# First normalisation, offset filter and corner table of a two-layer network: two stages made one

**Profile.** One profiled execution on the slowest core, in us unless ns is written; L12 is line 12 of the kernel. 1 busy time (PEld: TensorE's weight loads), 2 busy tenths in 40 slices (PEclk: granted clock), 3 DMA queues, 4 the chain that ended last, 5 costly groups with the idle time before them and its releaser, 6 DMA issues. The chain is left out here.

```text
span 7352.2 us, 97504 instructions
## 1 busy us (share of the span) xinstructions
PE 5220.0 (71%) x22750; PEld 3177.5 (43%) x22750; DVE 5419.5 (74%) x10543; ACT 4493.3 (61%) x11843; POOL 4856.3 (66%) x4603
## 2 busy tenths in 40 slices
PE   4766766767667666776666776676889957757758
PEld 4544444434444444443443443333544425626634
DVE  3677777777777777777777777773879989989951
ACT  1666666666666666666666666775347759959820
POOL 1777777777777777777777777772049946927900
PEclk9999999998999999999999999888999978978968
DMA  6787878878788788887887878885100012222235
GB/s 178 224 250 235 250 238 247 249 235 250 238 246 250 235 250 247 239 249 238 248 249 236 250 237 245 294 279 182 32 21 32 32 43 70 103 94 86 99 125 185
DMA packets 588813, 1414.01 MB, mean 192 GB/s; under 512 B 94115, under 2 KB 258224, under 8 KB 583856
## 3 DMA queue, kind: packets, MB, share of 16 engines
q0 software_dynamic: 308224, 1006.95, 45.8%
q1 hardware_dynamic: 277938, 398.67, 16.2%
q10 hardware_dynamic: 2304, 4.20, 0.2%
HBM read 1323.02 MB, written 85.86 MB: 192 GB/s over the span
## 5 line engine op out<-in xcount | busy, mean ns | idle before, releaser
L722 POOL DMA_INDIRECT st_corners<-corner_table,df_rows x3840 | 3649.3, 950 | 1249.6 <-issue 1049.2
L1144 ACT ACTIVATE st_corners<-st_corners,df_share 128x128 f32<-128x128 f32 x3840 | 1225.7, 390 | 1570.6 <-DMA st_corners<-corner_table,df_rows 1521.9
L1024 PE MATMUL df_acc_ps<-df_turned,df_tapw 128*128 128x512 f32 x3840 | 2001.6, 647 | 32.0 <-DMA df_tapw<-in_tap_w_dram 28.7
L1013 PE MATMUL df_turn_ps<-main_ident,df_sampled 128*128 128x128 f32 x3840 | 646.3, 294 | 1441.0 <-DVE df_sampled L768 1386.7
L1013 PEld LDWEIGHTS df_turn_ps<-main_ident,df_sampled 128*128 128x128 f32 x3840 | 445.8, 149 | 2220.7 <-issue 2106.3
L763 DVE TENSOR_TENSOR st_corners<-st_corners,df_part_ps 128x512 f32<-128x512 f32 x960 | 660.5, 688 | 864.6 <-ACT df_part_ps L1144 852.3
L1144 ACT ACTIVATE df_part_ps<-st_corners,df_share 128x128 f32<-128x128 f32 x3840 | 1178.8, 351 | 31.2 <-DVE df_sampled L768 30.3
L1001 PE MATMUL df_conv_ps<-st_ow,df_patch 128*128 128x147 f32 (+1 forms) x6272 | 993.7, 306 | 0.0
L1024 PEld LDWEIGHTS df_acc_ps<-df_turned,df_tapw 128*128 128x128 f32 x3840 | 737.7, 210 | 568.5 <-issue 535.6
L1001 PEld LDWEIGHTS df_conv_ps<-st_ow,df_patch 128*128 128x128 f32 x6272 | 895.4, 201 | 8.8 <-issue 7.8
L752 DVE TENSOR_TENSOR st_corners<-st_corners,df_weight_ps 128x512 f32<-128x512 f32 x960 | 657.6, 685 | 284.3 <-DMA st_corners<-corner_table,df_rows 279.3
(11 more groups left out here) (367 smaller groups left out, 5708.2 us busy)
## 6 DMA issues: line engine op xcount, KB each, us to landing
df_tapw<-in_tap_w_dram SPq DMA_DIRECT2D x962, 128.0 KB
sc_c_row<-c SPq DMA_DIRECT2D x128, 512.0 KB, 3.7
st_corners<-corner_table,df_rows POOLq DMA_INDIRECT x3840
y_b<-df_y SPq DMA_DIRECT2D x128, 256.0 KB, 5.3
l1f_w<-in_w_dram SPq DMA_DIRECT2D x32, 1024.0 KB, 6.9
corner_table<-st_corners SPq DMA_DIRECT2D x16, 1024.0 KB
fu_spare<-y_b SPq DMA_DIRECT2D x64, 256.0 KB, 5.5
f_y_in<-y_b SPq DMA_DIRECT2D x64, 256.0 KB, 6.0
```

The costliest lines, as they stand in the source:

```text
L722: nc.gpsimd.indirect_dma_start(corners[slot][:, j].rearrange("p v c -> p (v c)"), None, table, bass.IndirectOffsetOnAxis(ap=rows[slot][:, ...
L1013: t = nc.tensor.transpose(turn_ps[pair][:, j * TILE:(j + 1) * TILE], sampled[pair][:, j, :], ident[:])
L1024: m = nc.tensor.matmul(acc_ps[:, h, :], tapw[pair][:, h * P:(h + 1) * P], turned_sb[pair][:], start=first, stop=last, skip_group_check=not ...
L1144: nc.scalar.activation(dst, src, ACT.Copy, scale=share[slot][:, j - VT, v:v + 1]).then_inc(weighed_a, 1)
```

**Starting point.**

| | us |
|---|---|
| median of 3 runs (lowest, highest) | 7337.28 (7335.67, 7344.59) |
| the profiled execution | 7353.96 |
| its span | 7352.2 |
| busy PE, DVE, ACT, POOL | 5220.0, 5419.5, 4493.3, 4856.3 |

**Computes.**

```
xn = _ln_c(x)                     # normalised over the channels of each pixel
for each branch (k = 7, 3, 1, 1):
    offset = conv2d(xn, off_w, off_b)          # 2*k*k values for each pixel
    mask   = 2 * sigmoid(conv2d(xn, mod_w, mod_b))
    for each of the k*k taps:
        py, px = pixel + tap + offset          # a position between pixels
        sample = the 4 corners around it, weighed bilinearly, times mask
    y = sum over taps of reg_w[tap] . sample   # 256 outputs
```

**Modification.** It does five things.

1. Stage 1 has eight input buffers. ScalarE issues eight loads at once, then one for each group that has been transposed. The loops are unrolled. VectorE writes its result straight into `tok`, and GpSimd copies nothing.
2. The offset filter of group 0 runs in stage 1: its first half in seven parts between the transposes of groups 1 to 7, its second half in those of groups 8 to 14, with ScalarE's shifted copies taken from the padded image two at a time. Sorting and the sigmoid follow there too. The weights are issued when the second buffer has landed, and TensorE waits for them in group 1.
3. Each image has a table and a semaphore of its own, and each is written in two parts (after 4 and 8 groups), all of it in stage 1, in DMAs of 0.5 MB. Image 1's `tok` shares its memory with the output buffers `y`. GpSimd waits for image 1's table at group 8, ScalarE at the first store.
4. Stage 2 starts with the tap loads, the strip of group 1, the copy of the padded images and the constants. In group 0 SyncE issues eight more tap loads before it waits for the strip of group 2.
5. VectorE makes group 0's positions, indices and the four lists first, then factors and weights, then the image sums.

```diff
 # table_writer
-    def image(b):
+    def image(b, part):
+        count = TILES // B // TABLE_PARTS
         for r in range(2):
-            src = tok[r * W:(r + 1) * W, b * (TILES // B):(b + 1) * (TILES // B), :]
+            src = t.tok[b][r * W:(r + 1) * W, part * count:(part + 1) * count, :]
...
 # image_norm, SyncE
-            sp.dma_start(t.ow[:, :, :, 0:c3], d["ow4"]).then_inc(t.loaded, 16)
+            sp.wait_ge(x_loaded[1], 16)
+            sp.dma_start(t.ow[:, :, :, 0:C3], d["ow4"]).then_inc(t.loaded, 16)
...
-            sp.wait_ge(kept, 2 + GPB)
-            image(0)
+            for b in range(B):
+                for part in range(TABLE_PARTS):
+                    sp.wait_ge(normed, b * GPB + (part + 1) * (GPB // TABLE_PARTS))
+                    image(b, part)
 # image_norm, TensorE
+            turn(0)
+            for g in range(GROUPS):
+                if g + 1 < GROUPS:
+                    turn(g + 1)
+                if g == CONV_FROM[0]:
+                    pe.wait_ge(constant, 2)
+                    pe.wait_ge(t.loaded, 16 * OFFSET_LOADS)
+                for half in range(2):
+                    if 0 <= g - CONV_FROM[half] < PARTS:
+                        convolve(nc, pe, t, 0, half, g - CONV_FROM[half], PARTS)
+                turn_back(g)
 # image_norm, ScalarE
+            for g in range(RING):
+                load(g)
+            act.wait_ge(constant, 1)
+            for g in range(GROUPS):
+                root(g)
+                if g + RING < GROUPS:
+                    act.wait_ge(turned, g + 1)
+                    load(g + RING)
...
+                if g >= 1:
+                    put_back(g - 1)
+                if g == CONV_FROM[1]:
+                    sort(nc, act, t, 0, 0)
+                if g in SHIFTS:
...
+                    shift_rows(nc, t, fu.xpad[:, 0, row:row + HALF_ROWS, :], shifts)
+            sort(nc, act, t, 0, 1)
+            put_back(GROUPS - 1)
 # deformable, SyncE
-            sp.dma_start(strip[:], fu.xpad[:, 0, 0:STRIP_ROWS, :]).then_inc(strip_loaded, 16)
+            for tap in range(LAG):
+                load_tap(0, tap, tap)
+            sp.dma_start(strip[:], fu.xpad[:, 0, ROWS:ROWS + STRIP_ROWS, :]).then_inc(strip_loaded, 16)
             for b in range(B):
                 sp.dma_start(xp_dram[:, b], fu.xpad[:, b]).then_inc(padded_out, 16)
-            image(1)
...
-            sp.wait_ge(padded_out, 16 * B)
-            sp.wait_ge(averaged, 1)
-            sp.wait_ge(strip_free, 1)
-            load_strip(0, 1)
-            for tap in range(LAG):
-                load_tap(0, tap, tap)
 # deformable, GpSimd
+                if g == GPB and isinstance(tap, int) and tap == 0:
+                    pool.wait_ge(t.written[1], 16 * TABLE_PUTS)
...
-            pool.wait_ge(t.written, 16 * (BORDER_PUTS + B * IMAGE_PUTS))
+            pool.wait_ge(t.written[0], 16 * TABLE_PUTS)
 # deformable, VectorE, after clearing
+            dve.wait_ge(t.loaded, 16 * OFFSET_LOADS)
+            positions(0)
+            indices(0, 0)
+            dve.wait_ge(index_ready, 1)
+            dve.sem_inc(summed, SLOTS)
+            for slot in range(SLOTS):
+                list_rows(0, slot, slot)
+            factors(0)
+            weights(0, 0)
+            for tap in range(2):
+                deal(0, tap, tap)
...
-            dve.wait_ge(loaded, 16 * OFFSET_LOADS)
-            positions(0)
-            indices(0, 0)
-            factors(0)
-            weights(0, 0)
-            dve.wait_ge(index_ready, 1)
-            for slot in range(SLOTS):
-                list_rows(0, slot, slot)
...
 # deformable, TensorE
-            for c, half in ((0, 0), (0, 1), (1, 0)):
-                convolve(c, half, 0, 1)
+            convolve(nc, pe, t, 1, 0, 0, 1)
 # deformable, ScalarE
-            stage(0, 0)
-            sort(0, 0)
-            stage(0, 1)
-            sort(0, 1)
             stage(1, 0)
             group_loop(act, unit, after)
```

More of the change, by code:

```diff
@@ L251, in _, with table_writer @@
                 act.wait_ge(chan_free, 2 + GROUPS)
[L254 to L261, removed]
+TABLE_PARTS = 2
+def table_writer(sp, tables, t):
+    quads = [tables[b].rearrange("(y x) (v h c) -> y x v h c", y=QSIDE, v=2, h=2) for b in range(B)]
     def borders(zeros):
@@ L288, with convolve @@
-IMAGE_PUTS = 8
+TABLE_PUTS = 4 + 8 * TABLE_PARTS
 STRIP_ROWS = SPAN // W + 2 * HALO
 HALF_ROWS = STRIP_ROWS - SPAN // W // 2
-def image_norm(nc, ident, d, table, t, fu):
+SORTS = 3
+CONV_TAPS = sorted(((ky, kx) for kx in range(KMAX) for ky in range(KMAX)), key=lambda t: t == (HALO, HALO))
+C3, C1 = 3 * TAPS_OF[0], 3 * (TAPS_OF[0] + TAPS_OF[1])
+OFFSET_LOADS = 9
+def convolve(nc, pe, t, c, half, part, parts):
+    work = [None, *CONV_TAPS]
+    share = -(-len(work) // parts)
+    for tap in work[part * share:(part + 1) * share]:
+        if tap is None:
+            pe.wait_ge(t.patched, KMAX * (2 * c + half) + 1)
+            if c > 0 or half > 0:
+                pe.wait_ge(t.sorted_out, (c * TPG + 2 * half) * SORTS)
+            for second in range(2):
+                nc.tensor.matmul(t.conv_ps[:, second, 0:COLS], t.ones[:], t.bias[:], start=second == 0,
+                                 stop=False, skip_group_check=second > 0)
+            continue
+        ky, kx = tap
+        middle = tap == (HALO, HALO)
+        inner = 2 <= ky <= 4 and 2 <= kx <= 4
+        n = COLS if middle else C1 if inner else C3
+        if ky == 0:
+            pe.wait_ge(t.patched, KMAX * (2 * c + half) + kx + 1)
+        for second in (1, 0):
+            closes = middle and second == 0
+            row = ky + 2 * second
+            m = nc.tensor.matmul(t.conv_ps[:, second, 0:n], t.patch[:, kx, row * W:(row + 2) * W],
+                                 t.ow[:, ky, kx, 0:n], start=False, stop=closes, skip_group_check=not closes)
+            if middle:
+                m.then_inc(t.convolved, 1)
@@ L298, in image_norm @@
+def image_norm(nc, ident, d, tables, t, fu):
     x_dram, eps = d["x"], 1e-6
+    RING = 8
+    PARTS = 7
+    CONV_FROM = (1, 1 + PARTS)
+    SHIFTS = {CONV_FROM[half] + i: (half, range(2 * i, min(2 * i + 2, KMAX))) for half in range(2) for i in range(4)}
     with ExitStack() as ctx:
@@ L372, in _ @@
         @block.vector
         def _(dve):
[L374 to L400, removed]
@@ L405, in _ @@
             nc.gpsimd.memset(fu.xpad, 0.0).then_inc(cleared, 1)
[L406 to L412, removed]
+            pool.wait_ge(cleared, 2)
         @block.scalar
         def _(act):
-            def load(b, gl, s):
-                at = slice(gl * SPAN, (gl + 1) * SPAN) if isinstance(gl, int) else bass.ds(gl * SPAN, SPAN)
-                nc.scalar.dma_start(x_in[s][:], x_dram[b, :, at]).then_inc(x_loaded[s], 16)
@@ L635, in _ @@
         def _(sp):
-            _, image = table_writer(sp, table, t.tok, t.written)
             def load_strip(b, gl):
@@ L977, in _ @@
             pe.sem_inc(multiplied, 4)
-            def convolve(c, half, part, parts):
-                work = [None, *conv_taps]
-                share = -(-len(work) // parts)
-                for tap in work[part * share:(part + 1) * share]:
-                    if tap is None:
-                        pe.wait_ge(patched, KMAX * (2 * c + half) + 1)
-                        if c > 0 or half > 0:
-                            pe.wait_ge(sorted_out, (c * TPG + 2 * half) * SORTS)
-                        for second in range(2):
-                            nc.tensor.matmul(conv_ps[:, second, 0:COLS], ones[:], bias_sb[:], start=second == 0,
-                                             stop=False, skip_group_check=second > 0)
-                        continue
-                    ky, kx = tap
-                    middle = tap == (HALO, HALO)
-                    inner = 2 <= ky <= 4 and 2 <= kx <= 4
-                    n = COLS if middle else c1 if inner else c3
-                    if ky == 0:
-                        pe.wait_ge(patched, KMAX * (2 * c + half) + kx + 1)
-                    for second in (1, 0):
-                        closes = middle and second == 0
-                        row = ky + 2 * second
-                        m = nc.tensor.matmul(conv_ps[:, second, 0:n], patch[:, kx, row * W:(row + 2) * W],
-                                             ow_sb[:, ky, kx, 0:n], start=False, stop=closes,
-                                             skip_group_check=not closes)
-                        if middle:
-                            m.then_inc(convolved, 1)
             def turn(g, tap, pair):
```

256 lines of the change are left out of this document (132 added, 124 removed).

**Outcome.** New time over old: 0.9932, so faster.

The kernel after takes 7290.24 us (median of 4 runs, 7284.9 to 7293.78) beside 7338.85 for the one before (a fourth run has joined the three of 7337.28): 0.9932 of it, 95% interval 0.9915 to 0.9949. Forecast were 7289 and a range of 7270 to 7320. The profiled execution took 7284.9, its span 7283.1.

The account below looks back on a forecast made before the run. GpSimd's gather issue was taken to bound the kernel from 190 to 5012 us. First gather -57.5 us and new wait +9.4 gave -48.3, taken off the median 7337.28: 7289 us, range 7270 to 7320.

Parts of the forecast that it names:

- The 25th gather moves the end: GpSimd's gathers set the pace from 190 to 5012 us; whatever moves them moves the end one for one.
- The new waits: Stage 1 ends 14.3 us after the last group, on table writes; GpSimd stands 9.4 us at the 25th gather, behind the strip.
- the 108 us of the merged stage: Normalisation and filter together in stage 1: last group normalised at 108 us, bounds 100 and 127.
- The 3 us for semaphores: Term of the merged stage's sum: 3 us for semaphores.
- The wait for the second half: Merged stage: short seventh parts and the second half's wait for the first's sorting and a shifted copy, 3.5 us together.
- The low start: Merged stage: the filter starts at the low clock, costing 2.5 us.
- The rival with the slow packets: Transposes at the low clock and late weights: merged stage done at 127, time 7308 to 7317; chance 0.10.
- Eight buffers are what makes this possible: Stage 1: eight input buffers make it possible for the filter to be nearly free, and cost nothing more.
- Low clock throughout: Rival: the low clock holds the merged stage, done at 154 to 169; time 7351 to 7373; chance 0.05.
- no overlap: Rival: filter and normalisation still run one behind the other; 7330 to 7345 us; chance 0.05.
- no new wait: Rival: the strip's load does not stand behind the table, the first gather's 57.5 us stay; 7280; chance 0.08.
- The sum: 25th gather at 172.2 against 220.55, so -48.3 us: -57.5 for the first gather, +9.4 for the new wait.

Follow-up runs that it names:

- e4: Kernel after with each image's table written in one part instead of two: 7312.92 us, 0.9958 of before.
- e3: Kernel after with group 1's shifted copies taken straight from the padded image in SBUF, without the strip's load: 7288.04 us, 0.9926 of before.
- e11: Kernel after with ScalarE's sorting of group 1's first half, and copies for its second, after tap 3 instead of tap 1: 7285.00 us, 0.9922 of before.
- e6: Kernel after with two input buffers instead of eight: 7288.16 us, 0.9927 of before.
- e7: Kernel after with three input loads, then the filter's weights, then the other five inputs: 7282.20 us, 0.9919 of before.
- e10: The kernel before, unchanged, run once more (one execution): 7344.99 us.
- e12: e8 plus e11, with the padded copy cut into 16 pieces behind the tap loads of taps 2 to 9: 7259.86 us, 0.9891 of before.
- e1: Kernel after with the last half of image 1's table written in stage 2, behind the tap loads, ahead of the strip: 7301.97 us, 0.9944 of before.
- e8: Kernel after with edits of e7 and e3, table's last half behind the tap loads, earlier credit, no empty accumulator copies: 7265.65 us, 0.9898 of before.

**Why the prediction came true, and where it was wrong.**

**The 25th gather moves the end: shown.** Over the twelve changed versions listed above it lies between 133.5 and 184.5, and the median less this start stays within 4 us. Only the kernel before falls out of line, as told below.

**The new waits: right, in place and size.** SyncE's last table writes end the stage 15.9 us after the last group is normalised (14.3 forecast); e4 shows that they set it. The first gather follows the next stage's start by 9.4 (9.3). The strip is there 24.0 behind the last group (24.8), and GpSimd stands 8.47 at the 25th gather (9.4); e3 takes half of that wait away, e11 all of it at that gather.

**The mis-sized term: the 108 us of the merged stage.** The last group was normalised at 98.68. The filter started at 27.45 (28), so the stage behind it took 71.2 and not 80. Three terms were too large. A packet of four transposes is shown as 0.60, but the next begins 0.44 behind it (35.10, 35.54, 35.98 above): 26 packets cost 11.4, not 16. The 3 us for semaphores were nothing, since no row between the parts shows idle time. The wait for the second half was 1.6, not 3.5.

**The low start: right in size, its cause open.** The first 28 filter instructions took 6.36 us where later 32 took 4.17, so 2.7 more than at that rate (2.5 forecast). The prediction called this a start at the low clock, but the granted clock is recorded at 1.00, the 2.4 GHz level, over the whole stretch (busy by stretch, as the earlier trace rows):

```profile
28.00:62.00 34.00, 34.00 (x247) 33.60 (x246) 14.81 (x69) 8.19 (x16) 0.00 (x0) 1.00 0.63 174
```

In the next stage, behind 23.85 us without work, the same filter starts as slowly with 0.50 recorded, the 1.2 GHz level: 19 instructions from 125 to 129, 0.21 us each.

The packets before the filter still take 1.11 (at 11.14, behind a break of 3.94), and those between its parts 0.60. The rival with the slow packets came to nothing: the point was 98.68 and not 127. The Trainium skill (TensorE: Matmul & The Clock Gate, Part 4: PE-mode transpose) says that transposes don't count as busy for the clock as matmuls do; the recorded clock is 1.00 at both kinds of packets, so no row here shows that rule at work.

**"Eight buffers are what makes this possible": wrong.** Two do as well (e6). The loads ahead of the weights even hold the filter up: 3 us by e6, and 7 by e7, which issues the weights first.

**The other rivals.** Low clock throughout is refuted: a filter instruction took 4.17 / 32 = 0.130 us. So is no overlap, for the filter ran from 27.45 between the transposes, and no new wait, for GpSimd stood 8.47.

**The sum was right by two errors, and so by luck.** The 25th gather came 56.7 us sooner instead of 48.3, mostly the 9.3 of the mis-sized term. The medians differ by 48.6. That before's profiled execution was long was rightly taken off: e10 has the same start with shorter taps. Yet behind the 25th gather before's median leaves 7338.85 - 1.8 - 220.5 = 7117 us (1.8 lies outside the span), after's 7290.24 - 1.8 - 163.9 = 7125, and the other versions' 7124 to 7128. These 8 us balanced the error. For one pair of kernels that is inside the interval of the ratio (some 12 us either way), but every version shows it. Where they are lost stays open: both profiled executions of before were over its median, and in them the taps (4790, 4783) and the rest (2341.5, 2339.8) are no shorter than after's 4781.5 and 2337.7.

**What to carry to other kernels.**

When a stage ahead of a steady pace is shortened, follow the pace-setter to its next wait: here 64.9 us were won at the first gather and 8.47 lost again at the 25th, half of them behind one strip load in a queue of large writes (e3), all but 2 through the place of one sorting (e11). Then try each part of a change alone: eight buffers brought nothing, the earlier lists little, while e12, mostly another order of a few DMAs and of one sorting, was worth 30 us more. An order written for one bottleneck (the sorting after tap 1, the credit behind the constants) is to be read again when the bottleneck moves.

**What was not expected of the hardware.**

SyncE's queue took in eight half-megabyte writes in 15.78 us: the first two in 0.57 and 0.67, the later ones in 2.4 each. Small loads behind them stand as well: 3.08 for two of 128 KB.

Loads and gathers that ran beside other large transfers landed late here. The strip took 13.3 us in e1, beside gathers and right behind table writes, against 3.4 in the kernel after. Tap 2's corners took 20 us in e8, beside the padded copy of 5 MB, against some 10 in e12, where the first piece of that copy is issued only at 131.41. The Trainium skill (DMA: Bandwidth & Descriptors, SWDGE vs HWDGE vs iDMA) says that each DMA engine takes turns between the queues of the two kinds, GpSimd's and SyncE's. These late landings are in line with it; no row shows the turns themselves.
